# Folded cross-attention weights in f32 with 64 rows, two heads in the halves of the array, without low parts

## The chip, the cores and the metric

One core of a Trainium2 chip. The metric is the time of one execution in device microseconds (us). Engines: PE is TensorE (matmuls), PEld its weight loads, ACT is ScalarE, DVE is VectorE, POOL is GpSimd, SP is SyncE, which issues the loads. Before the change: 2785.42 us, the median of three runs (2780.9 to 2786.5).

## What is computed

Four attention stages on 8 sequences of 256 tokens with 128 features, all of them with a context of 64 rows of 64 features per sequence. The third is a decoder of six layers; each has 16-head self-attention, 16-head cross-attention to the context and a feed-forward part. The cross-attention of one layer, for the normalised input `tn` and the context `s`:

```python
kv = s @ kv_w;  k, v = split(kv);  q = tn @ q_w          # 16 heads of 64
scores = einsum("bhqd,bhkd->bhqk", q, k) / 8, masked
o = einsum("bhqk,bhkd->bhqd", softmax(scores), v)
t = reshape(o) @ o_w + o_b + t
```

The first stage is a cross-attention with 16 heads of 8 features and is done by the same functions, as layer -1.

## The kernel before

**Folding.** Per head, G = Wk Wq^T (64 x 128) and H = Wv Wo (64 x 128) are made once per layer (`gh`, 16 heads in two halves for G and two for H; `h0` makes H of layer -1). The context then meets G in C = G^T s^T (`cm`) and H in V' = s H (`vt`), so that scores are `tn` C (`cs`) and the output is the weights times V' (`co`). Work goes in groups of 512 tokens, which are two sequences: four groups `g` per layer. The document calls one pair (l, g) with l >= 0 a block; there are 24.

**High and low parts.** Many matmuls take float32r operands, and a value is kept as a cast high part and a low part (value minus high part). G and H are stored with the high part in rows 0 to 63 and the low part in rows 64 to 127, both of the same 64 numbers (`twice` in `gh`). The context is there as mHH and uHH (its cast, twice) and mLL and uLL (the low part, twice). So one head's product of 128 rows takes two matmuls.

**cm** (line 677): four steps c = 0..3 per block, each with four heads in one PSUM bank, eight matmuls of 128 columns; ScalarE casts the bank into C_hi (line 1047), VectorE subtracts it into C_lo (line 1280), which frees the bank. **vt** (line 712): two steps, each for one order of the two sequences, with four matmuls of 512 columns in two banks, copied out by ScalarE (line 1071) and VectorE (line 1299).

**Order.** `schedule()` writes one list of steps; every engine takes its part of each step in the order of that list and waits for semaphores. The self-attention goes in units of a pair of heads and a sequence: `qk`, `v`, `sc` (scores, line 848), `ex`, `nm` (GpSimd, line 1664), `tu` (transposes, line 860), `va` (line 879), `op` (line 893). Chains of steps of the cross-attention, layer norms (`ln_a` to `ln_d`) and feed-forward (`ff1`, line 922; `ff2`, line 931) go beside it, one piece at each tick. In `cross`, the layer norm and the four `cm` steps advance in the same ticks. In one block the list reads, shortened to what a reader needs:

```
ln_c(2,g-1) ln_b(1,g) cm0 | tu nm op | ln_n cm1 | qk | ln_d(2,g-1) ln_c(1,g) cm2
| v sc sc ex va | cm3 nm v | tu ex | ff1 ff1 ln_d(1,g) | tu nm op | ff1 ff1 vt0 | qk | vt1 | sc sc ex va ff2 cs
```

**PSUM.** Eight banks stand in a line (`Banks`). A step takes the first and puts it back at the end at once; the next taker waits for the last reader of the one before (`free`). `out` holds one bank for a whole group, so seven go round. `cm` takes 1 bank, `vt` 2, `v` 1, `sc` 2 per unit, `va` 1, `tu` 2, `qk` 2, `ff1` 1, `ln_d` 1, `gh` 2.

**Before layer 0** the list has `u` (high and low parts of the context), `wm` and `h0`, and the output gate `og_*` with `og_p` (high and low parts of the masked context). All of them wait for the group of loads `ld_in`.

Of the kernel before, what the change touches and what calls it, by code (L numbers as in the profile page):

```python
# [166 lines left out]
def schedule():  # L167
# [102 lines left out]
    def folded(l, g):  # L270
        for c in range(4):
            yield [("cm", l, g, c)]
# [23 lines left out]
    def output_gate():  # L296
        yield [("og_a",), ("og_x", 0)]
        for g in range(NG):
            yield [("og_s", g)]
            yield [("og_r", g)] + ([("og_x", g + 1)] if g + 1 < NG else [("og_g",)])  # L300
        yield [("og_m",)]
        yield [("og_p",)]
# [21 lines left out]
    add("u", 0)  # L324
    add("u", 1)
# [7 lines left out]
    for par in range(2):  # L333
        add("h0", par, 0)
        add("h0", par, 1)
        tick()
# [108 lines left out]
def decoder_kernel(nc, A, out):  # L445
# [3 lines left out]
    with ExitStack() as ctx:  # L449
# [19 lines left out]
        G = sb("G", [128, 2048], F32R)  # L469
        H = sb("H", [128, 2, 1024], F32R)  # L470
# [3 lines left out]
        uHH = sb("uHH", [128, NG, 3 * NCTX], F32R)  # L474
        uLL = sb("uLL", [128, NG, 3 * NCTX], F32R)
        mHH = sb("mHH", [128, CK], F32R)
        mLL = sb("mLL", [128, CK], F32R)
# [58 lines left out]
        cm_raw = workf[:, TOK:TOK + CK]  # L536
        ctxT, v1 = ptf[:, 0:CK], ptf[:, CK:2 * CK]
        ctx_pairs = ctxT.rearrange("p (a k) -> p a k", a=NG)
# [38 lines left out]
        def C_bank(ps):  # L577


            return ps[:, :].rearrange("p (c s k) -> p c s k", c=2, s=4)  # L580

        def C_part(C, c):
            return C[:, 2 * c:2 * c + 2, :, :].rearrange("p c s k -> p (c s k)")
# [27 lines left out]
        def tensor(pe):  # L611
# [68 lines left out]
            def cm(l, g, c):  # L680
                ps, before = banks.take("cm", l, g, c, free=("dve_cm", l, g, c))
                on.wait_ge(*at(*before))
                if l >= 0:
                    on.wait_ge(*at("dve_gh", l, "G", 1, 1))
                    on.wait_ge(*at("pool_m"))
                else:
                    on.wait_ge(*at("dve_k0"))
                    on.wait_ge(*at("dve_wm", c // 2, 4 * (c % 2) + 2))
                    on.wait_ge(*at("pool_wm", c // 2, 4 * (c % 2) + 3))
                s = slice(128 * g, 128 * g + 128)  # L690
                for h in range(4 * c, 4 * c + 4):
                    par, hp = h % 2, h // 2
                    o = C_bank(ps)[:, hp % 2, 1:3, :] if par else C_bank(ps)[:, hp % 2, 0:4:3, :]
                    if l >= 0:
                        w = G[:, 1024 * par + 128 * hp:1024 * par + 128 * hp + 128]
                        pe.matmul(o, w, mHH[:, s].rearrange("p (b k) -> p b k", b=2), start=True, stop=False)
                        m = pe.matmul(o, w, mLL[:, s].rearrange("p (b k) -> p b k", b=2), start=False, stop=True)
                    else:
                        m = pe.matmul(o, WMq[:, 128 * h:128 * h + 128], kT0[:, s].rearrange("p (b k) -> p b k", b=2), start=True, stop=True)
                m.then_inc(up("pe_cm", l, g, c), 1)  # L700

            def h0(par, half):
                ps, before = banks.take("h0", par, half, free=("dve_h0", par, half))
                on.wait_ge(*at(*before))
                on.wait_ge(*at("pool_wm", 2 + par, 7))
                on.wait_ge(*at("dve_wm", 2 + par, 6))
                c = 1024 * par + 512 * half
                for twice in range(2):
                    m = pe.matmul(ps[64 * twice:64 * twice + 64, :], small("wv0"), WMo[:, c:c + 512], start=True, stop=True)
                m.then_inc(up("pe_h0", par, half), 1)  # L710

            def vt(l, g, par):
                on.wait_ge(*at("pool_u", 1))
                u = slice(NCTX * par, NCTX * par + 2 * NCTX)
                for half in range(2):
                    ps, before = banks.take("vt", l, g, par, half, free=("act_vt" if half else "dve_vt", l, g, par, 1))
                    on.wait_ge(*at(*before))
                    on.wait_ge(*(at("dve_gh", l, "H", par, half) if l >= 0 else at("dve_h0", par, half)))
                    r = H[:, par, 512 * half:512 * half + 512]
# [26 lines left out]
            def co(l, g, i, *_):  # L746
                ps, before = banks.take("co", l, g, i, free=("dve_co", l, g, i))
                on.wait_ge(*at(*before))
                on.wait_ge(*at("act_vt", l, g, 1, 1))
                on.wait_ge(*at("dve_vt", l, g, 1, 1))  # L750
                for hp in range(NHP):
                    on.wait_ge(*at("act_ct", l, g, i, hp // 4))
                    m = pe.matmul(ps[:, 0:DM], cpt[:, 128 * hp:128 * hp + 128], Vp[:, i // 2, hp, :], start=hp == 0, stop=hp == NHP - 1)  # L753
# [144 lines left out]
            def gh(l, what, half):  # L898
                qw, kw, vw_, o = stage[:, 0:1024], stage[:, 1024:1536], stage[:, 1536:2048], stage[:, 0:1024]
                lhs, rhs = (kw, qw) if what == "G" else (vw_, o)  # L900
                pair = []
                for par in range(2):
                    ps, before = banks.take("gh", l, what, par, half, free=("dve_gh", l, what, par, half))
                    on.wait_ge(*at(*before))
                    pair.append(ps)
                on.wait_ge(*(at("ld_cross", l) if what == "G" else at("ld_out", l)))
                for c in range(4):
                    hp = 4 * half + c
                    for twice in range(2):
                        for par in range(2):  # L910
                            p = slice(64 * par, 64 * par + 64)
                            m = pe.matmul(pair[par][64 * twice:64 * twice + 64, 128 * c:128 * c + 128], lhs[p, 64 * hp:64 * hp + 64],
                                          rhs[p, 128 * hp:128 * hp + 128], start=True, stop=True)
                            if c == 3 and twice:
                                m.then_inc(up("pe_gh", l, what, par, half), 1)
# [77 lines left out]
        def scalar(act):  # L993
# [18 lines left out]
            def u(i):  # L1012
                on.wait_ge(*at("ld_in"))
                dst, src = ((slice(0, 128), slice(0, 128)), (slice(128, 192), slice(0, 64)))[i]
                act.copy(uHH[:, :, dst], ctx_pairs[:, :, src]).then_inc(up("act_u", i), 1)

# [24 lines left out]
            def og_p():  # L1041
                on.wait_ge(*at("dve_m", 2))
                act.copy(mHH[:, :], cm_raw).then_inc(up("act_m"), 1)

            def cm(l, g, c):
                on.wait_ge(*at("pe_cm", l, g, c))
                act.copy(C_part(C_hi, c), banks.at("cm", l, g, c)[:, :]).then_inc(up("act_cm", l, g, c), 1)

            def h0(par, half):
                on.wait_ge(*at("pe_h0", par, half))  # L1050
                act.copy(H[:, par, 512 * half:512 * half + 512], banks.at("h0", par, half)[:, :]).then_inc(up("act_h0", par, half), 1)

# [13 lines left out]
            def vt(l, g, par):  # L1066
                on.wait_ge(*at("pe_vt", l, g, par, 1))
                ps = banks.at("vt", l, g, par, 1)
                for i in range(2):
                    p, b = slice(64 * i, 64 * i + 64), (i + par) % 2  # L1070
                    act.copy(Vp[p, b, 4:8, :], ps[p, :].rearrange("p (h d) -> p h d", h=4)).then_inc(up("act_vt", l, g, par, i), 1)
# [86 lines left out]
            def gh(l, what, half):  # L1158
                for par in range(2):
                    a = 1024 * par + 512 * half  # L1160
                    dst = G[:, a:a + 512] if what == "G" else H[:, par, 512 * half:512 * half + 512]
                    on.wait_ge(*at("pe_gh", l, what, par, half))
                    act.copy(dst, banks.at("gh", l, what, par, half)[:, :]).then_inc(up("act_gh", l, what, par, half), 1)
# [21 lines left out]
            do = dict(begin=begin, kv=kv, tn_x=tn_x, u=u, eg_a=eg_a, eg_b=eg_b, og_s=og_s, og_g=og_g, og_p=og_p, cm=cm, h0=h0, sw=sw,  # L1185
# [6 lines left out]
        def vector(dve):  # L1192
# [70 lines left out]
            def og_m():  # L1263
# [5 lines left out]
                dve.tensor_tensor(cm_raw, ctxT, m01, ALU.mult).then_inc(up("dve_m", 2), 1)  # L1269
# [8 lines left out]
            def cm(l, g, c):  # L1278
# [3 lines left out]
            def h0(par, half):  # L1282
                on.wait_ge(*at("act_h0", par, half))
# [590 lines left out]
```

## Time and profile before

| | |
|---|---|
| median of three runs | 2785.42 us |
| the profiled execution | 2782.86 us |
| its span, first to last instruction | 2781.0 us |
| mean granted TensorE clock | 0.974 of full speed |
| PE busy | 2589.8 us, 93% |
| DVE busy | 2166.6 us, 78% |
| ACT busy | 1898.8 us, 68% |
| POOL busy | 1494.9 us, 54% |
| chain that ended last, by engine | PE 56%, DVE 22%, POOL 14%, ACT 4% |

Durations of matmuls are pipelined, so what one costs is read from the start of one to the start of the next. A line of a timeline is: start, us until the last of it ended, engine, line, operation, output<-inputs, rows*columns, count, and in brackets the idle time of the engine before it with what ended it.

### The profile page before, as it was taken

Reading aid. Unit: us, or ns where it says so; the run is one execution under the profiler, and the core shown is the slowest. Engines: PE = TensorE matmul, PEld = TensorE weight load, DVE = VectorE, ACT = ScalarE, POOL = GpSimd, SP = SyncE. Lnnn points to the kernel's source line nnn. Section 1 sums busy time; section 2 is a strip of 40 time slices with the busy share of each in tenths; the row PEclk is TensorE's granted clock in tenths of the full one; section 3 lists DMA queues with packets and bytes.
Section 4 is the critical chain, followed back from the end, with each engine's and each line's share of the span. In section 5 each row is a group of like instructions: output and inputs, shape, how many; then the busy total and the mean of one; then the engine's idle time right before and its main releaser. Section 6 shows DMA issues by size and latency. Waiting matters only on the chain.

```text
span 2781.0 us, 56496 instructions
## 1 busy us (share of the span) xinstructions
PE 2589.8 (93%) x20794; PEld 2102.3 (76%) x20794; DVE 2166.6 (78%) x6547; ACT 1898.8 (68%) x5209; POOL 1494.9 (54%) x1579
## 2 busy tenths in 40 slices
PE   6579989999999999999999999999999999999985
PEld 3467767877877877887787787887887787787774
DVE  3667887887887887887788887788787788788764
ACT  3346766777777777777777777777777777776742
POOL 4335455665555565565565565575465565564542
PEclk7779999999999999999999999999999999999988
DMA  2000000000000000000000000000000000000000
GB/s 95 19 1 16 9 18 8 2 28 7 9 25 1 2 28 14 2 25 1 1 32 10 2 25 1 2 31 10 10 17 1 1 32 17 10 1 5 1 5 8
DMA packets 20306, 37.13 MB, mean 13 GB/s; under 512 B 2176, under 2 KB 9216, under 8 KB 19904
## 3 DMA queue, kind: packets, MB, share of 16 engines
q1 hardware_dynamic: 20032, 33.53, 3.8%
q8 instruction: 166, 2.72, 0.4%
q14 instruction: 108, 0.88, 0.1%
HBM read 32.47 MB, written 1.05 MB: 12 GB/s over the span
## 4 chain that ended last, share of the span: by engine, by line
PE 56%; DVE 22%; POOL 14%; ACT 4%; issue 2%; DMA 0%; SPq 0%; POOLq 0%; DVEq 0%
PE ps L879 7%; PE ps L860 7%; PE ps L848 6%; POOL work L1664 6%; PE ps L753 6%; DVE work L1460 5%; PE ps L616 4%; PE ps L893 4%; PE ps L618 4%; PE ps L617 4%; PE ps L931 3%; PE ps L743 3%; DVE lnbuf L1377 3%; PE ps L922 3%; POOL cwork L1600 3%
## 5 line engine op out<-in xcount | busy, mean ns | idle before, releaser
L1664 POOL TENSOR_TENSOR work<-work,rden 128x512 f32<-128x512 f32 x768 | 780.8, 1040 | 410.5 <-DVE rden L1466 410.5
L1146 ACT ACTIVATE work<-work,nmx 128x256 f32<-128x256 f32 x1536 | 762.6, 500 | 312.2 <-DVE nmx L1460 312.2
L1460 DVE CUSTOM_DVE_ANT_0 work<-ps,maskb,rowscale 128x256 f32<-128x256 f32 x1536 | 633.5, 478 | 27.6 <-PE ps L848 26.9
L860 PE MATMUL ps<-ident,work 128*128 128x128 f32 x3072 | 393.3, 274 | 6.5 <-DVE nmx L1460 3.3
L879 PE MATMUL ps<-pt,V 128*64 128x256 f32 x3072 | 376.5, 387 | 8.5 <-DVE qk_lo L1439 4.7
L860 PEld LDWEIGHTS ps<-ident,work 128*128 128x128 f32 x3072 | 345.9, 141 | 44.1 <-DVE nmx L1460 10.4
L1600 POOL TENSOR_TENSOR cwork<-cwork,cmx 128x1024 f32<-128x1024 f32 x94 | 178.9, 1903 | 305.1 <-DVE cmx L1317 304.8
L1439 DVE TENSOR_TENSOR qk_lo<-ps,qk_hi 128x512 fp32r<-128x512 f32 x384 | 251.1, 684 | 114.3 <-ACT qk_hi L1132 114.1
L1605 POOL TENSOR_TENSOR cwork<-cwork,crec 128x1024 f32<-128x1024 f32 x106 | 201.8, 1903 | 196.7 <-DVE crec L1331 196.5
L1470 DVE COPY pt<-ps 128x512 f32<-128x512 f32 x384 | 256.8, 678 | 50.9 <-PE ps L860 50.0
L879 PEld LDWEIGHTS ps<-pt,V 128*64 128x64 f32 x3072 | 204.5, 137 | 119.7 <-DVE qk_lo L1439 7.7
L1146 ACT ACTIVATION_READ_ACCUMULATOR work<-work,nmx 128x1 f32 x1536 | 291.9, 190 | 0.0
L1152 ACT COPY pt<-ps 128x512 f32<-128x512 f32 x384 | 222.8, 580 | 91.0 <-PE ps L860 90.7
L848 PE MATMUL ps<-qk_hi 64*128 64x256 f32 x1536 | 245.6, 310 | 22.2 <-ACT pt L1152 15.9
L1132 ACT CAST qk_hi<-ps 128x512 fp32r<-128x512 f32 x384 | 215.0, 589 | 60.5 <-PE ps L618 51.8
L753 PEld LDWEIGHTS ps<-Vp,cpt 128*128 128x128 f32 x1792 | 213.4, 194 | 18.0 <-issue 14.8
L753 PE MATMUL ps<-Vp,cpt 128*128 128x128 f32 x1792 | 224.0, 279 | 3.1 <-ACT cpt L1081 3.0
L848 PEld LDWEIGHTS ps<-qk_hi 64*128 64x128 f32 x1536 | 149.3, 185 | 98.7 <-issue 94.0
L848 PE MATMUL ps<-qk_lo,qk_hi 64*128 64x256 f32 x1536 | 221.7, 278 | 0.0
L848 PE MATMUL ps<-qk_hi,qk_lo 64*128 64x256 f32 x1536 | 221.4, 277 | 0.0
L1076 ACT ACTIVATE cwork<-cwork 128x1024 f32<-128x1024 f32 x106 | 112.3, 1059 | 143.3 <-POOL cwork L1600 118.8
L893 PE MATMUL ps<-wo,oT 128*128 128x128 f32 x1536 | 205.4, 277 | 3.6 <-ACT oT L1156 3.6
(223 smaller groups left out, 5543.9 us busy)
## 6 DMA issues: line engine op xcount, KB each, us to landing
wo<-in_wo SPq DMA_DIRECT2D x12, 256.0 KB, 2.8
stage<-in_cqT SPq DMA_DIRECT2D x6, 512.0 KB, 3.6
stage<-in_co SPq DMA_DIRECT2D x6, 512.0 KB, 3.5
w<-in_w SPq DMA_DIRECT2D x12, 256.0 KB, 2.8
stage<-in_wv SPq DMA_DIRECT2D x5, 512.0 KB, 5.3
stage<-in_wq SPq DMA_DIRECT2D x10, 256.0 KB, 3.7
stage<-in_wk SPq DMA_DIRECT2D x10, 256.0 KB, 4.3
wo<-in_mask SPq DMA_DIRECT2D x8, 256.0 KB, 2.7
```

Source lines behind the costliest of these rows:

```text
L753: m = pe.matmul(ps[:, 0:DM], cpt[:, 128 * hp:128 * hp + 128], Vp[:, i // 2, hp, :], start=hp == 0, stop=hp == NHP - 1)
L848: m = pe.matmul(pair[h][:, 256 * a:256 * a + 256], ql[p, hp % 2, 0, q], kl[p, hp % 2, 1, k], start=i == 0, stop=i == 2)
L860: m = pe.transpose(ps[:, 256 * kt + 128 * a:256 * kt + 128 * a + 128], P4[:, a, h, 128 * kt:128 * kt + 128], ident[:, :])
L879: m = pe.matmul(ps[64 * h:64 * h + 64, SEQ * b:SEQ * b + SEQ], V[:, 2 * b + kt, e], T[:, 512 * h + 256 * kt:512 * h + 256 * kt + 256], sta ...
L893: m = pe.matmul(ps[:, c], oT[:, c], wo[:, hp, :], start=hp == 0 and a == 0, stop=hp == NHP - 1 and a == GT - 1)
L1146: e = act.activation(P4[:, a, h, :], P4[:, a, h, :], ACT.Exp, bias=nmx[:, x, c:c + 1], scale=-1.0, accum_out=den[:, x, c:c + 1])
L1152: act.copy(T_of(l, u)[:, 0:512], banks.at("tu", l, u, 0)[:, :]).then_inc(up("act_tu", l, u), 1)
L1439: dve.tensor_tensor(qk_lo[:, hp % 2, i, :], ps[:, :], f(qk_hi[:, hp % 2, i, :]), ALU.subtract).then_inc(up("dve_qk", l, g, hp, i), 1)
L1460: k = dve.tensor_tensor_reduce(P4[:, a, h, :], ps[:, 256 * a:256 * a + 256], maskb[:, n, :], rowscale[:, n:n + 1], BIG, ALU.add, ALU.min, ...
L1470: dve.tensor_copy(T_of(l, u)[:, 512:1024], banks.at("tu", l, u, 1)[:, :]).then_inc(up("dve_tu", l, u), 1)
L1600: pool.tensor_tensor(P3, P3, cmx[:, x, :].unsqueeze(2).to_broadcast([128, NH, NCTX]), ALU.subtract).then_inc(up("pool_cs", l, g, i), 1)
L1664: pool.tensor_tensor(P4[:, a, :, :], P4[:, a, :, :], r, ALU.mult).then_inc(up("pool_nm", l, u, a), 1)
```

## The change

G and H are kept once, in f32, two heads in the two halves of the rows: `gh` makes 8 calls per half instead of 16, in one bank, and ScalarE copies the bank; no subtraction. The context is not split: `ctx_m` is the masked context, `ctx_u` a context that is loaded with the two sequences in one order in rows 0 to 63 and in the other in rows 64 to 127. `cm` becomes two steps of eight heads, with two banks, one for even and one for odd heads, in the list at the places of the first and the third of the four, with nothing at those of the second and fourth. Each `vt` step has two matmuls, one in each half of the rows. `u`, `og_p` and VectorE's part of `gh` and `h0` go.

```diff
     def folded(l, g):
-        for c in range(4):
-            yield [("cm", l, g, c)]
+        for half in range(2):
+            yield [("cm", l, g, half)]
+            yield []
...
-        G = sb("G", [128, 2048], F32R)
-        H = sb("H", [128, 2, 1024], F32R)
+        G = sb("G", [128, 1024])
+        H = sb("H", [128, 1024])
...
-            def cm(l, g, c):
-                ps, before = banks.take("cm", l, g, c, free=("dve_cm", l, g, c))
-                on.wait_ge(*at(*before))
+            def cm(l, g, half):
+                pair = []
+                for par in range(2):
+                    ps, before = banks.take("cm", l, g, half, par, free=("dve_cm", l, g, half, par))
+                    on.wait_ge(*at(*before))
+                    pair.append(ps)
...
+                for c in range(4):
+                    hp = 4 * half + c
+                    for par in range(2):
+                        o = pair[par][:, 128 * c:128 * c + 128]
+                        if l >= 0:
+                            p = slice(64 * par, 64 * par + 64)
+                            mm = pe.matmul(o, G[p, 128 * hp:128 * hp + 128], ctx_m[p, s], start=True, stop=True)
...
-                    pe.matmul(ps[:, :], uHH[:, g, u], r, start=True, stop=False)
-                    pe.matmul(ps[:, :], uLL[:, g, u], r, start=False, stop=True).then_inc(up("pe_vt", l, g, par, half), 1)
+                for par in range(2):
+                    p = slice(64 * par, 64 * par + 64)
+                    mm = pe.matmul(pair[par][:, :], ctx_u[p, 128 * g:128 * g + 128], H[p, 512 * half:512 * half + 512], start=True, stop=True)
...
-                on.wait_ge(*at("dve_cm", l, g, 3))
                 for half in range(2):
+                    on.wait_ge(*at("dve_cm", l, g, half, 1))
                     ps, before = banks.take("cs", l, g, i, half, free=("dve_cs", l, g, i, half))
...
-            def cm(l, g, c):
-                on.wait_ge(*at("act_cm", l, g, c))
-                dve.tensor_tensor(C_part(C_lo, c), banks.at("cm", l, g, c)[:, :], f(C_part(C_hi, c)), ALU.subtract).then_inc(up("dve_cm", l, g, c), 1)
+            def cm(l, g, half):
+                for par in range(2):
+                    on.wait_ge(*at("act_cm", l, g, half, par))
+                    ps = C_bank(banks.at("cm", l, g, half, par))
+                    dve.tensor_tensor(C_part(C_lo, half, par), ps, f(C_part(C_hi, half, par)), ALU.subtract).then_inc(up("dve_cm", l, g, half, par), 1)
...
-            def gh(l, what, half):
-                for par in range(2):
-                    a = 1024 * par + 512 * half
-                    dst = G[64:128, a:a + 512] if what == "G" else H[64:128, par, 512 * half:512 * half + 512]
-                    on.wait_ge(*at("act_gh", l, what, par, half))
-                    ps = banks.at("gh", l, what, par, half)
-                    dve.tensor_tensor(dst, ps[64:128, :], f(dst), ALU.subtract).then_inc(up("dve_gh", l, what, par, half), 1)
...
+                for i in range(2):
+                    sp.dma_start(ctx_u[64 * i:64 * i + 64, :], A["ctx_pairs"][i]).then_inc(up("ld_in", by=16), 16)
```

## Rows read from the trace of the kernel before

**Rows 1.** Windows: stretch, its length, PE busy (records), PE clock, DMA share, GB/s.

```profile
1100.00:1500.00 400.00, 391.55 (x3220) 1.00 0.04 12
```

**Rows 2.** Sums of waits: who <- for whom, us in all, times, longest.

```profile
PE ps L696 <- DVE C_lo L1280: 15.0, 22, 2.9
```

**Rows 3.** Chain of waits through one block: start, us, engine, output, line.

```profile
1266.88 0.69 DVE C_lo L1280
...
1268.33 2.04 POOL work L1664 x2
...
1271.84 1.12 DVE lnbuf L1377 x4
1272.95 0.61 DVE C_lo L1280
...
1273.61 0.33 PE ps L696
...
1293.49 0.70 DVE cwork L1315
```

**Rows 4.** Timelines of ScalarE and TensorE in that block, around the wait.

```profile
1266.28 0.57 ACT L1047 CAST C_hi<-ps 128x512 fp32r<-128x512 f32 x1
...
1271.08 1.95 PE L879 MATMUL ps<-pt,V 128*64 128x256 f32 x16
1273.61 0.33 PE L696 MATMUL ps<-mHH,G 128*128 128x128 f32 x1 [0.59 <-DVE C_lo L1280]
...
1274.56 0.45 PE L616 MATMUL ps<-wv_hi,tn_hi 128*128 128x512 f32 x1
...
1275.30 1.03 PE L860 MATMUL ps<-ident,work 128*128 128x128 f32 x8
```

**Rows 5.** TensorE's timeline at the end: f32 matmuls of 64 rows in both halves.

```profile
2734.78 0.72 PE L977 MATMUL ps<-hT 64*128 64x128 f32 x8
2735.43 2.05 PE L753 MATMUL ps<-Vp,cpt 128*128 128x128 f32 x16
```

**Rows 6.** TensorE's timeline from `sc` over `va` and `v` to `tu`.

```profile
1256.80 0.38 PE L848 MATMUL ps<-qk_hi 64*128 64x256 f32 x2
1257.02 0.28 PE L848 MATMUL ps<-qk_lo,qk_hi 64*128 64x256 f32 x2
1257.13 0.28 PE L848 MATMUL ps<-qk_hi,qk_lo 64*128 64x256 f32 x2
...
1258.41 1.95 PE L879 MATMUL ps<-pt,V 128*64 128x256 f32 x16
1260.29 0.50 PE L616 MATMUL ps<-wv_hi,tn_hi 128*128 128x512 f32 x1
...
1261.10 1.03 PE L860 MATMUL ps<-ident,work 128*128 128x128 f32 x8
```

**Rows 7.** TensorE's timeline: second half of `ff1`, second `vt`, the step behind it.

```profile
1280.09 1.88 PE L922 MATMUL ps<-lnbuf,w 128*128 128x512 f32 x4
...
1284.12 0.39 PE L720 MATMUL ps<-H,uHH 128*128 128x512 f32 x1
...
1285.12 0.39 PE L848 MATMUL ps<-qk_hi 64*128 64x256 f32 x2
```

**Rows 8.** TensorE's timeline beside `gh` of layer 3.

```profile
1510.05 0.51 PE L616 MATMUL ps<-C_hi,tn_hi 128*128 128x512 f32 x1 [0.79 <-DVE G L1487]
```

**Rows 9.** Timelines of SyncE and TensorE at the start.

```profile
2.39 0.58 SPq L1682 DMA_DIRECT2D hmask<-in_hmask  x1
...
37.15 5.95 PE L709 MATMUL ps<-Vp,hT 128*64 128x512 f32 x15
```

**Rows 10.** Windows around idle TensorE, columns as in rows 1.

```profile
450.60:454.00 3.40, 1.69 (x16) 1.00 0.00 0
...
2556.60:2560.05 3.45, 1.70 (x24) 1.00 0.27 76
2560.05:2563.50 3.45, 3.45 (x19) 0.51 0.02 5
```

More of the change, by code:

```diff
@@ L332, in schedule @@
         tick()
-    for par in range(2):
-        add("h0", par, 0)
-        add("h0", par, 1)
+    for half in range(2):
+        add("h0", half)
         tick()
@@ L686, in cm @@
                 else:
                     on.wait_ge(*at("dve_k0"))
-                    on.wait_ge(*at("dve_wm", c // 2, 4 * (c % 2) + 2))
-                    on.wait_ge(*at("pool_wm", c // 2, 4 * (c % 2) + 3))
+                    on.wait_ge(*at("dve_wm", half, 6))
+                    on.wait_ge(*at("pool_wm", half, 7))
                 s = slice(128 * g, 128 * g + 128)
[L691 to L699, printed above, removed]
@@ L700, in cm @@
-                m.then_inc(up("pe_cm", l, g, c), 1)
-            def h0(par, half):
-                ps, before = banks.take("h0", par, half, free=("dve_h0", par, half))
-                on.wait_ge(*at(*before))
[L705 to L716, printed above, removed]
-                    on.wait_ge(*at(*before))
-                    on.wait_ge(*(at("dve_gh", l, "H", par, half) if l >= 0 else at("dve_h0", par, half)))
-                    r = H[:, par, 512 * half:512 * half + 512]
-                    pe.matmul(ps[:, :], uHH[:, g, u], r, start=True, stop=False)
-                    pe.matmul(ps[:, :], uLL[:, g, u], r, start=False, stop=True).then_inc(up("pe_vt", l, g, par, half), 1)
+                for c in range(4):
[5 more added lines that the diff above has]
+                            mm = pe.matmul(o, G[p, 128 * hp:128 * hp + 128], ctx_m[p, s], start=True, stop=True)
+                        else:
+                            h = 2 * hp + par
+                            mm = pe.matmul(o, WMq[:, 128 * h:128 * h + 128], kT0[:, s], start=True, stop=True)
+                        if c == 3:
+                            mm.then_inc(up("pe_cm", l, g, half, par), 1)
@@ new lines, in h0 @@
+            def h0(half):
+                ps, before = banks.take("h0", half, free=("act_gh", -1, "H", half))
+                on.wait_ge(*at(*before))
+                c = slice(512 * half, 512 * half + 512)
+                for par in range(2):
+                    on.wait_ge(*at("pool_wm", 2 + par, 7))
+                    on.wait_ge(*at("dve_wm", 2 + par, 6))
+                for par in range(2):
+                    mm = pe.matmul(ps[64 * par:64 * par + 64, :], small("wv0"), WMo[:, 1024 * par + 512 * half:1024 * par + 512 * half + 512],
+                                   start=True, stop=True)
+                mm.then_inc(up("pe_gh", -1, "H", half), 1)
@@ new lines, in vt @@
+            def vt(l, g, half):
+                on.wait_ge(*at("ld_in"))
+                on.wait_ge(*at("act_gh", l, "H", half))
+                pair = []
+                for par in range(2):
+                    ps, before = banks.take("vt", l, g, half, par, free=("act_vt" if par else "dve_vt", l, g, half, 1))
+                    on.wait_ge(*at(*before))
+                    pair.append(ps)
+                for par in range(2):
+                    p = slice(64 * par, 64 * par + 64)
+                    mm = pe.matmul(pair[par][:, :], ctx_u[p, 128 * g:128 * g + 128], H[p, 512 * half:512 * half + 512], start=True, stop=True)
+                    mm.then_inc(up("pe_vt", l, g, half, par), 1)
@@ L900, in gh @@
                 lhs, rhs = (kw, qw) if what == "G" else (vw_, o)
[L901 to L905, printed above, removed]
+                ps, before = banks.take("gh", l, what, half, free=("act_gh", l, what, half))
+                on.wait_ge(*at(*before))
                 on.wait_ge(*(at("ld_cross", l) if what == "G" else at("ld_out", l)))
@@ L908, in gh @@
                     hp = 4 * half + c
[L909 to L915, printed above, removed]
+                    for par in range(2):
+                        p = slice(64 * par, 64 * par + 64)
+                        mm = pe.matmul(ps[p, 128 * c:128 * c + 128], lhs[p, 64 * hp:64 * hp + 64], rhs[p, 128 * hp:128 * hp + 128],
+                                       start=True, stop=True)
+                mm.then_inc(up("pe_gh", l, what, half), 1)
             def ff1(l, g, c, j):
@@ L1039, in og_g, with h0 @@
                 act.preload_act_table_set("natural_log_exp_and_others")
-            def og_p():
-                on.wait_ge(*at("dve_m", 2))
-                act.copy(mHH[:, :], cm_raw).then_inc(up("act_m"), 1)
-            def cm(l, g, c):
[L1046 to L1051, printed above, removed]
+            def cm(l, g, half):
+                for par in range(2):
+                    on.wait_ge(*at("pe_cm", l, g, half, par))
+                    act.copy(C_part(C_hi, half, par), C_bank(banks.at("cm", l, g, half, par))).then_inc(up("act_cm", l, g, half, par), 1)
+            def h0(half):
+                on.wait_ge(*at("pe_gh", -1, "H", half))
+                act.copy(H[:, 512 * half:512 * half + 512], banks.at("h0", half)[:, :]).then_inc(up("act_gh", -1, "H", half), 1)
             def sw(l, half):
@@ L1064, in wv, with vt @@
                 act.copy(wv_hi[:, 512 * half:512 * half + 512], raw_v(l, half)).then_inc(up("act_wv", l, half), 1)
-            def vt(l, g, par):
-                on.wait_ge(*at("pe_vt", l, g, par, 1))
-                ps = banks.at("vt", l, g, par, 1)
+            def vt(l, g, half):
+                on.wait_ge(*at("pe_vt", l, g, half, 1))
+                ps = banks.at("vt", l, g, half, 1)
                 for i in range(2):
-                    p, b = slice(64 * i, 64 * i + 64), (i + par) % 2
-                    act.copy(Vp[p, b, 4:8, :], ps[p, :].rearrange("p (h d) -> p h d", h=4)).then_inc(up("act_vt", l, g, par, i), 1)
+                    p = slice(64 * i, 64 * i + 64)
+                    act.copy(Vp[p, 1 - i, 4 * half:4 * half + 4, :], ps[p, :].rearrange("p (h d) -> p h d", h=4)).then_inc(up("act_vt", l, g, half, i), 1)
             def ce(l, g, i):
@@ L1158, in gh @@
             def gh(l, what, half):
-                for par in range(2):
-                    a = 1024 * par + 512 * half
-                    dst = G[:, a:a + 512] if what == "G" else H[:, par, 512 * half:512 * half + 512]
-                    on.wait_ge(*at("pe_gh", l, what, par, half))
-                    act.copy(dst, banks.at("gh", l, what, par, half)[:, :]).then_inc(up("act_gh", l, what, par, half), 1)
+                dst = (G if what == "G" else H)[:, 512 * half:512 * half + 512]
+                on.wait_ge(*at("pe_gh", l, what, half))
+                act.copy(dst, banks.at("gh", l, what, half)[:, :]).then_inc(up("act_gh", l, what, half), 1)
             def ff1(l, g, c, j):
@@ L1276, in wm, with cm @@
                         dve.tensor_scalar(dst, src, hmask[:, h:h + 1], None, ALU.mult).then_inc(up("dve_wm", i, c), 1)
-            def cm(l, g, c):
-                on.wait_ge(*at("act_cm", l, g, c))
-                dve.tensor_tensor(C_part(C_lo, c), banks.at("cm", l, g, c)[:, :], f(C_part(C_hi, c)), ALU.subtract).then_inc(up("dve_cm", l, g, c), 1)
-            def h0(par, half):
-                on.wait_ge(*at("act_h0", par, half))
-                dst = H[64:128, par, 512 * half:512 * half + 512]
-                dve.tensor_tensor(dst, banks.at("h0", par, half)[64:128, :], f(dst), ALU.subtract).then_inc(up("dve_h0", par, half), 1)
+            def cm(l, g, half):
+                for par in range(2):
+                    on.wait_ge(*at("act_cm", l, g, half, par))
+                    ps = C_bank(banks.at("cm", l, g, half, par))
+                    dve.tensor_tensor(C_part(C_lo, half, par), ps, f(C_part(C_hi, half, par)), ALU.subtract).then_inc(up("dve_cm", l, g, half, par), 1)
             def sm_b(i):
@@ L1292, in sm_b, with vt @@
                 dve.tensor_scalar(r, r, 0.0, -0.125, ALU.is_equal, ALU.mult).then_inc(up("dve_sm", i, 1), 1)
[L1294 to L1296 removed]
+            def vt(l, g, half):
+                on.wait_ge(*at("pe_vt", l, g, half, 0))
+                ps = banks.at("vt", l, g, half, 0)
                 for i in range(2):
[L1298 to L1299 removed]
+                    p = slice(64 * i, 64 * i + 64)
+                    dve.tensor_copy(Vp[p, i, 4 * half:4 * half + 4, :], ps[p, :].rearrange("p (h d) -> p h d", h=4)).then_inc(up("dve_vt", l, g, half, i), 1)
             def cs(l, g, i):
@@ L1733, in ld_out @@
             def ld_out(l):
-                for par in range(2):
-                    on.wait_ge(*at("pe_gh", l, "G", par, 1))
+                on.wait_ge(*at("pe_gh", l, "G", 1))
                 sp.dma_start(stage[:, 0:1024], A["co"][l]).then_inc(up("ld_out", l, by=16), 16)
@@ L1747, in ld_self @@
                 else:
-                    for par in range(2):
-                        on.wait_ge(*at("pe_gh", l - 1, "H", par, 1))
+                    on.wait_ge(*at("pe_gh", l - 1, "H", 1))
                     sp.dma_start(stage[:, 0:1024], A["wv"][l]).then_inc(up("ld_wv", l, by=16), 16)
@@ L1758, in ld_last @@
             def ld_last():
-                for par in range(2):
-                    on.wait_ge(*at("pe_gh", NLAYER - 1, "H", par, 1))
+                on.wait_ge(*at("pe_gh", NLAYER - 1, "H", 1))
                 sp.dma_start(ctx3, A["ctxT"]).then_inc(up("ld_last", 0, by=16), 16)
```

58 lines of the change are left out of this document (17 added, 41 removed).

## The prediction

> **What bounds the kernel now.** I read the windows first, then the sums of waits, then the chain of waits through one block and TensorE's timeline beside it. In the windows the reader is to see TensorE at 391.6 of 400 us and at full clock [rows 1]: it looks like the whole bound, so that work taken from it would come back one to one. The sums of waits say otherwise at one place: 22 times TensorE waits for the subtraction C_lo before a `cm` step [rows 2]. There are 24 blocks (l >= 0, g), so it is one wait per block and nearly every block has it. The chain shows what it means [rows 3]: up to 1273.6 the work that ends last is on ScalarE, VectorE and GpSimd, TensorE is ahead of it; from 1273.61 to 1293.49 it is TensorE alone, without a pause. TensorE's lead is therefore handed back once in each block, at the subtraction that ends at 1273.57, and only what TensorE does behind that point counts.
>
> **Why it waits there.** `out` holds one of the eight banks, seven go round in order. Between the third and the fourth `cm` step `v` takes one, the two `sc` four, `va` one; the fourth `cm` is the seventh take and gets the bank of the third. That one is freed by VectorE's subtraction, which stands behind `ln_c` in VectorE's order. So TensorE does `sc` and, from 1271.08, `va`, and then idles 0.59 us until 1273.61 [rows 4].
>
> **The change, part by part.** I follow the block at 1256 to 1294.
>
> 1. *cm in halves, before the sync point.* Before, a step is eight matmuls in 0.9 us (the fourth lies between 1273.61 and 1274.56 [rows 4]). Now a half is 16 records of 64 rows in pairs. The nearest row is L977, f32, 64x128, 128 columns: eight records take 0.65 us to the next step's start [rows 5]. At 0.107 a pair that is 0.43 and 0.22 for going into and out of the half-array form, so a `cm` half costs 8 x 0.107 + 0.22 = 1.08 us, two 2.2 against 3.7 us. Bounds: if pairs did not overlap, 1.93 a half (the 16 records by themselves 1.71); at the least 0.86. All four stand before the sync point, where TensorE waits anyhow, so I count nothing for the gain. Cover: TensorE would have to come later than VectorE, and with these sizes it comes 2.4 us earlier (point 3).
>
> 2. *VectorE before the sync point.* Where one C_lo subtraction stood (1266.88 [rows 3]) there are now two, for both banks of the first half. ScalarE's second cast follows the one of 1266.28 [rows 4] and ends about 1267.4, so it does not hold the second subtraction up. Behind them on VectorE stand the copy of `tu` and the reciprocal for `nm`, then GpSimd's two products (1268.33) and its Newton steps, then `ln_c` (1271.84), then the second half's subtractions. In the chain each waits for the one before, so all come 0.61 us later (1272.95 to 1273.56 is the length of one that follows another [rows 3]): the first subtraction of the second half ends at 1274.18 instead of 1273.57. The subtraction of `cm` 1 was not in the chain, its loss gains nothing. Bounds 0.5 and 0.75 us (strided output, price not in the trace, nearest row the contiguous one).
>
> 3. *What waits at the sync point.* All four banks of `cm` are now taken before `sc`. Counted on from the second half's first bank: its second, `v`, four of `sc`; the next take, the seventh, is `va`. So `va` waits for the subtraction, where before it had been done by then. TensorE restarts at 1274.22 with `va` (1.88, 1258.41 to 1260.29) and `v` behind it (0.81, 1260.29 to 1261.10 [rows 6]), 2.69 us until `tu`. Before it restarted at 1273.61 with `cm` 3 and `v` and reached `tu` at 1275.30, 1.69 us [rows 4]. Cost 1.00 and the 0.61 of point 2: `tu` and everything behind it is 1.61 us later. Queued behind `va` are `v`, `tu`, `ff1`, `op`, `vt`, `qk`, `sc`, `ff2` and `cs`, the whole stretch to 1293.49. VectorE loses its fourth C_lo there and has slack. Bounds: 0.9 if half the subtraction is hidden and the re-entry costs nothing, 2.0 if the mode change costs more.
>
> 4. *vt.* Four matmuls at 0.23 us (the step is 1.00 us, 1284.12 to 1285.12 [rows 7]) become two pairs of 512 f32 columns. Four records of that size take 1.72 us one after the other (`ff1`, L922 x4, 1.88 with the tail [rows 7]), so a pair of rows 0.43 and a step 0.86 + 0.22. The first `vt` of a block, between `ff1` and `qk`, pays for both ends and for the slower start of the step behind it (1.08 + 0.11 + some 0.05 = 1.24 against 4 x 0.23 = 0.93: +0.3); the second runs into `sc`, which has the same form: 0. Both stand behind the sync point: +0.3 us. Bounds -0.1 and, without overlap, +1.9.
>
> 5. *gh.* Half the calls, but two instead of four lie beside each other, so eight slots as before: 0 on TensorE. 48 subtractions of about 0.69 and 24 casts go; they lie beside TensorE's work. At one place per layer boundary they do not: `cs` waits 0.79 us for the subtraction of G [rows 8] and will find its bank free. -0.8 x 5 = -4 us; bounds 0 and -8.
>
> 6. *Start.* Two more loads are issued ahead of the first matmul, which waits for all of this group: 0.58 us each as the row of `hmask` [rows 9], +1.2. Half of `h0` goes (15 of its 16 records take 5.95 us at the low clock [rows 9]), about -3, and low parts on GpSimd in front of the first mask steps, about -1. Together -2.5 us; bounds -6 and +2.
>
> In the Trainium skill, page "TensorEngine Tiling", section "Tiling Modes, Key Properties", a change of tiling mode drains TensorE. The rows agree: `sc` needs 0.22 us before its second pair and 0.11 before its third [rows 6]. Were a drain 0.16 us at each end of the first `vt` instead of 0.11, the sum would rise by 22 x 0.1 = 2 us.
>
> 7. *Clock.* After the first half TensorE idles about 1.4 us (the second half needs both banks of the first), after `sc`, which ends at about 1271.8, another 2.4. Where 1.75 us between `sc` pairs were idle, the next stretch had a clock of 0.51 [rows 10]; with 1.7 us idle beside `va`, 450.60 to 454.00, the clock stayed at 1.00. I expect the low level (1.2 GHz) after the sync point in about half of the blocks, and there 3.4 us at 0.51 with TensorE in the chain, 1.5 us lost: 22 x 0.5 x 1.5 = +16. Bounds 0 and 33.
>
> **Sum.** 22 blocks x (1.61 + 0.3) = +42; the first block has no such wait and the last lies differently, 0 for both. 42 - 4 - 2.5 + 16 = +51.5. The profiled execution took 2782.9 us (span 2781.0), 2.5 below the median 2785.4, well inside the three runs. 2782.9 + 51.5 = **2834 us**. Its own range: per block 1.5 to 2.2 (33 to 48), clock 8 to 28, rest -9 to -3: 2815 to 2856.
>
> **Rivals.**
> *No drop of the clock* (0.22): as above without point 7, 2818 us. For it: the full clock held from 450.60 on with 1.7 us idle.
> *TensorE is the bound after all* (0.12), the other side: the mechanism is the bank of the second half's first pair. If it is free before `sc` ends, at about 1271.8, nothing waits and less work is less time: 24 x (3.7 - 2.2 - 0.3) = -29, with points 5 and 6 2747 us. It decides from there: VectorE would have to be 2.4 us earlier than I place it. For it [rows 1]; against it the 22 waits, and that the change puts a subtraction in front of `ln_c` and takes none from the chain. In the Trainium skill "TensorEngine Tiling", "PSUM Bottleneck", says that tiling speeds up TensorE and not the emptying of PSUM; by that rule this rival falls.
> *Row halves do not overlap in f32* (0.06), the change then does not do what it says: `cm` as long as before, no long idle time and no drop of the clock, but `vt` +1.1 and +0.8: 22 x 3.5 = +77, less 6.5: 2853 us. Against it L977.
> *The gains and the sync cancel* (0.05): `va` is not late because another bank is free; within 0.2% of 2785.
>
> **How the numbers follow.** Forecast 0.55, rivals as given. This kernel's runs tell about 0.2%, 5.6 us, from no change. Faster 0.12, same 0.05, slower 0.83. The range reaches from 2800 (below the case without the drop) to 2856 (the case without overlap); what is left out is the faster rival, no change, and a little above.
>
> **What would show it.** The records of `cm` (l >= 0) in pairs that start together, 0.107 us from pair to pair (1). Two C_lo in a row ahead of the `tu` copy, `ln_c` 0.6 us later against the `cm` before it (2). A wait of `va` (L879) for C_lo, about 2.4 us, 22 times, in place of the 15 us at `cm` (3). `vt` in 0.43 steps (4). No wait of `cs` for G (5). Low clock between 1.0 and 0.5 through the middle of the run, where it is 1.00 now (7). A period from block to block of 102 to 104.5 us. I am wrong if `va` does not wait, or if TensorE's busy time falls and the period with it.

## The result, and the profile after

The changed kernel takes 2815.9 us (median of four runs, 2814.7 to 2818.0) against 2783.2 us (2780.5 to 2786.5) before: ratio 1.0118, 95% interval 1.0100 to 1.0135. It is slower by 32.8 us; 2834 us was forecast, with a range of 2800 to 2856. The profiled execution took 2816.3 us, its span is 2814.0 against 2781.0 us, so the traces have 33.0 us between them.

**Less work, longer time.** TensorE's window of the same stretch as [rows 1], with the same columns:

```profile
1100.00:1500.00 400.00, 380.16 (x3130) 1.00 0.04 12
```

TensorE is busy for 380.2 of 400 us instead of 391.6. In the whole execution it is busy for 2569.4 us, where it was 2589.8: it has less to do, and it waits more. For whom, the sums of waits of after say (us in all, times, longest), where [rows 2] had one line of 15.0 us:

```profile
PE ps L881 <- DVE C_lo L1269: 52.0, 22, 5.3
...
PE ps L693 <- DVE C_lo L1269: 28.1, 21, 1.3
```

L881 is `va`, L693 is `cm`. Both wait for the subtraction C_lo: `va` 2.4 us at each of 22 places, the second `cm` half 1.3 us at each of 21.

**One block.** TensorE's timeline of after in the block of [rows 4 and 6]; the reader is to look for the idle time in brackets:

```profile
1268.00 1.95 PE L881 MATMUL ps<-pt,V 128*64 128x256 f32 x16
...
1271.66 1.16 PE L693 MATMUL ps<-ctx_m,G 64*128 64x128 f32 x16
1272.75 1.09 PE L862 MATMUL ps<-ident,work 128*128 128x128 f32 x8
...
1277.91 1.16 PE L693 MATMUL ps<-ctx_m,G 64*128 64x128 f32 x16 [1.34 <-DVE C_lo L1269]
1279.00 0.50 PE L609 MATMUL ps<-wv_hi,tn_hi 128*128 128x512 f32 x1
...
1283.81 1.95 PE L881 MATMUL ps<-pt,V 128*64 128x256 f32 x16 [2.22 <-DVE C_lo L1269]
1285.69 0.50 PE L609 MATMUL ps<-wv_hi,tn_hi 128*128 128x512 f32 x1
...
1286.49 1.03 PE L862 MATMUL ps<-ident,work 128*128 128x128 f32 x8
...
1298.23 1.95 PE L881 MATMUL ps<-pt,V 128*64 128x256 f32 x16
```

And VectorE's timeline of after beside it (x2 are the two subtractions of a half):

```profile
1276.47 1.29 DVE L1269 TENSOR_TENSOR C_lo<-ps,C_hi 128x512 fp32r<-128x512 f32 x2 [1.08 <-ACT C_hi L1036]
1277.68 0.68 DVE L1454 COPY pt<-ps 128x512 f32<-128x512 f32 x1
1278.28 0.17 DVE L1450 RECIPROCAL rden<-den 128x4 f32<-128x4 f32 x1
1278.36 1.26 DVE L1423 TENSOR_TENSOR qk_lo<-ps,qk_hi 128x512 fp32r<-128x512 f32 x2
1282.04 1.12 DVE L1361 TENSOR_SCALAR lnbuf<-t,mv 128x128 f32<-128x128 f32 x4 [2.42 <-POOL mv L1585]
1283.08 1.28 DVE L1269 TENSOR_TENSOR C_lo<-ps,C_hi 128x512 fp32r<-128x512 f32 x2
```

The first subtraction of the second half ends at 1283.76 and releases `va`. VectorE itself stood idle for 2.42 us just before, ahead of `ln_c` (L1361), which waited for GpSimd; the subtractions are queued behind it.

The `va` that ends the block, in the timeline of before:

```profile
1287.04 1.95 PE L879 MATMUL ps<-pt,V 128*64 128x256 f32 x16
```

The three `va` of before start at 1258.41, 1271.08 and 1287.04, those of after at 1268.00, 1283.81 and 1298.23: later by 9.59, 12.73 and 11.19. The middle one loses 3.14 us, and 1.54 come back until the next, since the fourth `cm` with its wait no longer follows it. Net: +1.60 us per block. Of 21 blocks from the third on, 16 show these two steps within 0.03 us; in five the 1.54 does not come back, and there the granted clock fell. One of the five, at a layer boundary, in the windows of after, columns as above, and in its timeline:

```profile
1489.00:1495.00 6.00, 5.34 (x28) 0.72 0.04 11
```

```profile
1489.66 2.46 PE L881 MATMUL ps<-pt,V 128*64 128x256 f32 x16 [2.23 <-DVE C_lo L1269]
1492.05 0.80 PE L609 MATMUL ps<-wv_hi,tn_hi 128*128 128x512 f32 x1
1492.64 0.63 PE L610 MATMUL ps<-wv_lo,tn_hi 128*128 128x512 f32 x1
```

**gh.** `cs` at a layer boundary, answering to [rows 8]. Before, the second half of `cs` starts 1.19 us after the last matmul of the first half, in after 0.24 us: it follows without a wait. First the timeline of before, whose next line is that of [rows 8], then that of after:

```profile
1508.86 0.40 PE L618 MATMUL ps<-C_hi,tn_lo 128*128 128x512 f32 x1
```

```profile
1524.60 0.39 PE L611 MATMUL ps<-C_hi,tn_lo 128*128 128x512 f32 x1
1524.84 0.40 PE L609 MATMUL ps<-C_hi,tn_hi 128*128 128x512 f32 x1
```

### The profile page after: what moved, and what is told of

The parts are those of the page before. It is cut to its first block, busy times and chain, and to the rows that moved or that the text cites. A ratio compares the mean times of both kernels' runs of the same rounds, so it can differ in the third digit from the quotient of the medians.

```text
span 2814.0 us, 55686 instructions
## 1 busy us (share of the span) xinstructions
PE 2569.4 (91%) x20402; PEld 2043.1 (73%) x20402; DVE 2131.9 (76%) x6495; ACT 1895.7 (67%) x5180; POOL 1492.9 (53%) x1576
## 3 DMA queue, kind: packets, MB, share of 16 engines
q8 instruction: 164, 2.69, 0.4%
## 4 chain that ended last, share of the span: by engine, by line
PE 58%; DVE 22%; POOL 13%; ACT 5%; issue 2%; DMA 0%; SPq 0%; POOLq 0%; DVEq 0%
PE ps L881 9%; PE ps L862 7%; PE ps L850 6%; PE ps L755 6%; POOL work L1631 5%; DVE work L1444 5%; PE ps L609 4%; PE ps L895 4%; PE ps L611 4%; PE ps L610 4%; PE ps L745 3%; PE ps L928 3%; PE ps L919 3%; DVE lnbuf L1361 3%; POOL cwork L1567 3%
## 5 line engine op out<-in xcount | busy, mean ns | idle before, releaser
L881 PE MATMUL ps<-pt,V 128*64 128x256 f32 x3072 | 382.6, 392 | 60.2 <-DVE C_lo L1269 52.0
L881 PEld LDWEIGHTS ps<-pt,V 128*64 128x64 f32 x3072 | 206.8, 138 | 175.3 <-DVE C_lo L1269 56.7
L755 PEld LDWEIGHTS ps<-Vp,cpt 128*128 128x128 f32 x1792 | 213.6, 194 | 18.5 <-issue 14.4
```

What stands on the lines that cost most here:

```text
L881: m = pe.matmul(ps[64 * h:64 * h + 64, SEQ * b:SEQ * b + SEQ], V[:, 2 * b + kt, e], T[:, 512 * h + 256 * kt:512 * h + 256 * kt + 256], sta ...
```

## The experiments

The theory: the loss comes from the place of the second half's subtractions in VectorE's order, and from the bank that `va` takes. The main rival: the f32 matmuls of 64 rows cost it. Ratios are to the kernel before on the same chip. "Step per block" is, as above, how much later `va` comes from one block to the next against the kernel before.

**e1_half1_first.** In the changed kernel the second `cm` half goes ahead of `ln_c` in its step.

```diff
-            yield from beside(layer_norm(l, 1, g), [[]] + list(folded(l, g)))
+            for steps in beside(layer_norm(l, 1, g), [[]] + list(folded(l, g))):
+                yield sorted(steps, key=lambda s: s[0] != "cm" or s[3] != 1)
```

> The changed kernel, with the second cm half (its cast and its two subtractions C_lo too) ahead of ln_c in the order of the step instead of behind it; nothing else. Theory (the cost is the wait of va for the C_lo subtraction, which stands behind ln_c on VectorE): the subtractions then run in VectorE's 2.42 us idle time ahead of ln_c, the 22 waits of va of 2.36 us each go, TensorE restarts up to 2.4 us earlier in each block: 2816 - 22 x 2.4 = 2763 us; if VectorE's next steps (only 1.2 us earlier) are late next, 2816 - 22 x 1.2 = 2790 us. Rival (the f32 row-half instructions themselves are dearer on TensorE, the wait is slack that something else would fill): 2816 us, unchanged within 6.

Measured: 2760.2 us, ratio 0.9924 (0.9909 to 0.9939). VectorE's and TensorE's timelines of this kernel in the same block:

```profile
1261.35 1.29 DVE L1270 TENSOR_TENSOR C_lo<-ps,C_hi 128x512 fp32r<-128x512 f32 x2
1263.70 1.11 DVE L1362 TENSOR_SCALAR lnbuf<-t,mv 128x128 f32<-128x128 f32 x4 [1.06 <-POOL mv L1586]
```

```profile
1263.17 1.95 PE L882 MATMUL ps<-pt,V 128*64 128x256 f32 x16
```

The subtractions lie in VectorE's idle time, `ln_c` waits for GpSimd as before, `va` waits for nothing. Per block `va` gains 2.06 us against after, 45 us in 22 blocks, and the falls of the clock behind `va` do not come, which is worth 8.8 us (e8). That is 54 of the 56 us between the two times, by two neighbours in a list that change places; no matmul was touched. The rival falls; so does the worry that VectorE's next steps would be late.

**e2_order_only.** The kernel before with the new order alone.

```diff
-        for c in range(4):
-            yield [("cm", l, g, c)]
+        for half in range(2):
+            yield [("cm", l, g, 2 * half), ("cm", l, g, 2 * half + 1)]
+            yield []
```

> The kernel before with the new order alone: its four cm steps two and two, the pairs where the halves of the changed kernel stand; the arithmetic (low parts, 128 rows, fp32r) is that of before. Theory (place and banks cost, not the arithmetic): va waits for C_lo in 22 blocks, 1.5 to 2.4 us each, the period from block to block rises by 1.6 us: 2783 + 22 x 1.6 = 2818 us. Rival (f32, half rows and the form changes of cm and vt cost it): no wait at va, 2783 us within 6.

Measured: 2817.1 us, ratio 1.0129 (1.0113 to 1.0146), as slow as the whole change. Its sum of waits, with L880 for `va`:

```profile
PE ps L880 <- DVE C_lo L1281: 51.0, 22, 4.4
```

The order makes the loss, with the old arithmetic. Per block `va` loses 3.13 us as in after, but gets 1.83 back instead of 1.54: the old `vt` is 0.3 us shorter than the new one. That the two times are so close is in part chance: in the profile of e2 the clock fell behind `va` in seven blocks, not five, and its `cs` still waits for G.

**e3_v_ahead.** In the changed kernel the `v` behind the second half goes ahead of it, so that `va` takes the bank of that `v`.

```diff
+    for i, (one, two) in enumerate(zip(plan, plan[1:])):
+        if one[0] == "cm" and one[1] >= 0 and one[3] == 1 and two[0] == "v":
+            plan[i], plan[i + 1] = two, one
```

> The changed kernel with the v step that follows the second cm half put ahead of it (all engines). Seven banks go round, so va then takes the bank of this v, which ScalarE frees early, and the next v takes the bank that C_lo frees. Theory (point 3, who gets the bank decides): va (1.88 us) runs in the idle time and only v waits, 22 x 1.88 = 41 us: 2816 - 41 = 2775 us; the wait for C_lo stands at the v behind va, about 0.5 us each. Rival (TensorE waits there for VectorE's data whatever the bank): 2816 us within 6.

Measured: 2786.5 us, ratio 1.0018 (1.0009 to 1.0027). Of 41 us 29 came, and of these some 9 are the falls of the clock, which this kernel does not have behind `va`; per block `va` gains 0.87 us against after. TensorE's timeline of this kernel:

```profile
1271.42 1.95 PE L884 MATMUL ps<-pt,V 128*64 128x256 f32 x16
1274.45 0.50 PE L612 MATMUL ps<-wv_hi,tn_hi 128*128 128x512 f32 x1 [1.08 <-DVE C_lo L1272]
...
1275.26 1.25 PE L865 MATMUL ps<-ident,work 128*128 128x128 f32 x8
1276.66 1.98 PE L922 MATMUL ps<-lnbuf,w 128*128 128x512 f32 x4 [0.15 <-DVE nmx L1447]
...
1286.70 0.28 PE L853 MATMUL ps<-qk_hi,qk_lo 64*128 64x256 f32 x2
1287.10 0.38 PE L853 MATMUL ps<-qk_hi 64*128 64x256 f32 x2
```

`va` runs in the idle time, as the theory says: the bank decides who waits. But VectorE still does the subtractions behind `ln_c`, and its softmax steps (L1447) come after them. TensorE, earlier now, meets them: `tu` to the next `va` takes 12.73 us (1275.26 to 1287.99) against 11.74 in after (1286.49 to 1298.23). Of this 1.0 us, 0.5 lies between `tu` and `ff1` (1.40 us instead of 0.87), with the wait for L1447, and 0.3 is a pause between two pairs of `sc`, which start 0.40 us apart (1286.70 to 1287.10) instead of 0.12. So about 1 of the 1.88 us turned into smaller waits. The size I gave was wrong, since I had counted only the next thing on TensorE.

**e4_second_later.** In the changed kernel the second subtraction of the first half goes behind the copy of `tu` and the reciprocal, as a step `cm_b` of VectorE alone.

```diff
-                for par in range(2):
+                for par in pars or (range(2) if half or l < 0 else (0,)):
...
+            plan.insert(j + 1 if plan[j][0] == "nm" else j, ("cm_b", *plan[i][1:]))
```

> The changed kernel with one VectorE instruction moved: the second C_lo subtraction of the first half behind the copy of tu and the reciprocal for nm instead of ahead of them. Theory (point 2, the chain copy, reciprocal, nm, mv, ln_c, C_lo is 0.61 us longer by it): 22 x 0.61 = 13.4 us back, 2802.5 us, the wait of va from 2.36 to about 1.75 us. Rival (the chain hangs on another step, the cast C_hi or the statistics): 2816 us within 4.

Measured: 2800.9 us, ratio 1.0063 (1.0040 to 1.0086), close to 2802.5, but by another sum. The four runs lie between 2790.5 and 2804.3 us, with mean granted clocks from 0.970 down to 0.962; the profile is that of the slowest. In it the second half waits longer for the later bank, and behind that wait the clock fell in 16 of the 21 blocks from the third on. Window and timeline of this kernel:

```profile
1277.00:1281.00 4.00, 3.42 (x19) 0.57 0.00 0
```

```profile
1277.58 2.08 PE L697 MATMUL ps<-ctx_m,G 64*128 64x128 f32 x16 [2.00 <-DVE C_lo L1276]
...
1282.74 1.95 PE L885 MATMUL ps<-pt,V 128*64 128x256 f32 x16
```

At the low level `cm` takes 2.0 us instead of 1.1, and `sc` then ends later than the subtraction: `va` is 0.06 to 0.16 us earlier per block than in after, no more. In the five blocks at full clock it is 0.60 earlier, which is point 2's 0.61. Most of the 12 us between the two profiles is the five falls of the clock behind `va` in after, which this kernel does not have (5 x 1.55 us). With other mean clocks the other runs will have another sum; they were not traced.

**e5_before_first, e7_before_third_first, e6_both_first.** The same exchange in the kernel before, with the first and third `cm` step ahead of `ln_b` and `ln_c` (e5) or with the third alone (e7), and in the changed kernel with both halves (e6). The remarks in the diff name the runs.

```diff
-            yield from beside(layer_norm(l, 1, g), [[]] + list(folded(l, g)))
+            for steps in beside(layer_norm(l, 1, g), [[]] + list(folded(l, g))):
+                yield sorted(steps, key=lambda s: s[0] != "cm")                    # e5, e6
+                yield sorted(steps, key=lambda s: s[0] != "cm" or s[3] != 2)       # e7
```

> The kernel before with its first and third cm steps ahead of ln_b and ln_c of their own step (order within the step alone). Theory (TensorE waits there only because C_lo stands behind the layer norm; with that wait gone TensorE's own work is the bound): the 22 waits at the fourth cm go, faster than 2783: 2760 to 2770 us, and slower than the changed kernel in the same order by what cm, vt and gh then cost on TensorE, (3.7 - 2.2 - 0.3) us x 24 + 7 = 36 us. Rival (the new arithmetic is worth nothing even there, another engine bounds): the same time as the changed kernel in that order.

> The kernel before with its third cm step alone ahead of ln_c: the same edit as in the run with the second half of the changed kernel ahead (2760 us). Theory: the wait of 0.59 us at the fourth cm goes, 22 x 0.6 = 13 us, 2770 us; the arithmetic of the change is then worth some 10 us of TensorE. Rival (the change's arithmetic carries the gain of that run): 2783 us within 6.

> The changed kernel with both cm halves ahead of ln_b and ln_c of their own step. Theory (what is left in the order with only the second half ahead is the 1.3 us wait of the second half for the bank of the first, 21 times): the first half's subtractions come 1 us earlier, that wait goes too, 2760 - 21 x 1.3 = 2733 us. Rival (another wait takes its place: va needs the copies of tu, or VectorE's statistics are late by the two subtractions ahead of them): 2760 us within 6, or slower.

Measured: e5 2755.5 us, ratio 0.9904 (0.9887 to 0.9921); e7 2765.9 us, 0.9944 (0.9929 to 0.9958); e6 2736.5 us, 0.9837 (0.9823 to 0.9852), the fastest of all. In e7 the step per block is -0.60, the wait of [rows 4]; in e5 -1.14; in e6 -1.53. e5 is faster than the 2760 to 2770 us that I expected: with the first step ahead too, the third `cm` also starts 0.37 us sooner behind the step before it, and of the pauses in `sc` one of 0.3 us is gone and one of 0.2 us is new. e7 against e1, the same exchange, shows the new arithmetic worth nothing per block there (-0.60 against -0.46), as the second half still waits for C_lo in e1; the 5.7 us between their times are less than the 6.7 us that the boundaries give (gh below). TensorE's windows of e5 and of e6:

```profile
1100.00:1500.00 400.00, 393.69 (x3274) 1.00 0.04 12
```

```profile
1100.00:1500.00 400.00, 393.07 (x3232) 1.00 0.04 12
```

So the arithmetic of the change is worth something once these waits for C_lo are gone: 2755.5 - 2736.5 = 19 us. I expected 36, of which 29 in the blocks. Per block 1.2 us were to come and 0.39 come through (1.53 - 1.14), 8.6 us in 22 blocks; 6.7 us come from the boundaries, and most of the rest lies before the second block. One of the sums of waits of e6 has grown, from 2.2 us in five places in e5:

```profile
PE ps L851 <- DVE qk_lo L1424: 10.4, 25, 1.7
```

`sc` (L851) now waits for VectorE's `qk_lo`, 0.4 us a block; 0.2 of it come back, in a pause between the pairs of this `sc` that e5 has and e6 has not. About 0.5 of the 0.8 that are missing is the price of `cm` itself, which I had too low: see point 1 below.

**e8_sc_twice.** The changed kernel with the two `sc` between the second half and `va` done twice: 1.42 us of extra work in TensorE's idle time.

```diff
-                for a in range(2):
+                times = 2 if u % 16 in (6, 7) and (l or g) else 1
+                for a in [a for a in range(2) for _ in range(times)]:
```

> The changed kernel with the two sc steps that stand between the second cm half and va done twice, into the same banks: 1.42 us more work for TensorE in the idle time of 2.36 us ahead of va, nothing else. Theory on the clock (the low stretches behind va in five blocks, 3.4 us at 1.2 GHz and 1.5 us lost in each, come from the idle time ahead of va): they go, 2816 - 5 x 1.5 = 2808 us, va still starts at C_lo. Rival 1 (the low stretches have another cause): 2816 us. Rival 2 (TensorE is the bound there after all): 2816 + 22 x 1.4 = 2847 us.

Measured: 2804.9 us, ratio 1.0083 (1.0068 to 1.0098): 11 us faster than the changed kernel with more to do. The sum of waits of `va` (L883) and the window that answers to 1489 to 1495 in after:

```profile
PE ps L883 <- DVE C_lo L1271: 20.0, 22, 3.8
```

```profile
1482.00:1488.00 6.00, 5.56 (x34) 1.00 0.04 11
```

`va` starts at C_lo as before, with 0.78 us of idle time instead of 2.2. Against after, `va` gains 1.50 to 1.63 us in exactly the five blocks with the low clock, 0.93 in the second block, and 0.03 us or less at this place in the others: 8.8 us. So the low clock was a cost of the idle time, and that was its size. (The two profiles also differ by 4.7 us up to the `va` of the first block, where the code is the same.)

## Why the prediction was right in sign and too long by 18 us

| term | predicted, us | measured, us |
|---|---|---|
| `tu` and all behind it later, per block | +1.61 | +1.60 |
| `vt`, per block | +0.30 | +0.30, less 0.30 for a pause that goes |
| 22 blocks | +42 | +35.2 |
| gh | -4 | -6.7 (5 x 1.34) |
| start, to the first block's `va` | -2.5 | -2.9, not settled |
| the first block, behind its `va` | 0 | -1.5 |
| the second block, beyond 1.60 and the clock | 0 | +1.2 |
| clock | +16 | +8.8 |
| behind the last `va` | 0 | -1.1 |
| sum | +51.5 | +33.0 |

**The clock was the mis-sized term.** Point 7 expected the low level behind the sync point in half of the blocks; it came in five of 21 there, and partly in the second. The price of one, 1.5 us, was right. The rival "no drop of the clock", 2818 us, lies nearer to the time, but by luck and not for its reason: the drops are there, and other terms fell short by as much. The length of the idle time did not tell how often: 2.2 us ahead of `va`, behind 1.3 us ahead of `cm`, cost the clock in five or six blocks of 22, much the same waits in e2 (51.0 us in all) in seven, 2.0 us ahead of `cm` in the profile of e4 in 16 of 21.

**A pause in the kernel before.** In `sc` behind the second `vt` of before, a timeline shows what I had not looked for:

```profile
1285.82 0.28 PE L848 MATMUL ps<-qk_hi,qk_lo 64*128 64x256 f32 x2
1286.13 0.39 PE L848 MATMUL ps<-qk_hi 64*128 64x256 f32 x2
```

One pair follows the other by 0.31 instead of 0.12 us. This `sc` takes 1.92 us to `va` (1285.12 [rows 7] to 1287.04); in e2, where TensorE comes later, 1.62 us. I took the stretch from 1273.61 to 1293.49 as TensorE alone, so that all of a delay would come through; 0.30 us of each is absorbed there. That is 22 x 0.3 = 6.6 us of the error of 18.5, and with the clock (7.2) and gh (2.7) most of it.

**Point by point.** (1) A `cm` half takes 1.09 us from its first matmul (1271.66 to 1272.75), and 1.08 was worked out from L977; 16 records in that time, where 1.71 us was the sum without overlap, show that pairs in the row halves overlap in f32. But the sum left out the way in: the step ahead of it, the same eight transposes, runs 0.97 us until `cm` starts, where it ran 0.79 us before (1261.10 [rows 6] to 1261.89). TensorE's timelines of after and of before:

```profile
1270.69 1.03 PE L862 MATMUL ps<-ident,work 128*128 128x128 f32 x8
1271.66 1.16 PE L693 MATMUL ps<-ctx_m,G 64*128 64x128 f32 x16
```

```profile
1261.89 0.31 PE L696 MATMUL ps<-mHH,G 128*128 128x128 f32 x1
```

With some 0.05 us more for the step behind it, two halves save about 1.0 us per block (from e5 to e6) and not 1.5. This had no weight for the forecast: the gain is worth nothing ahead of the wait, as counted, and e2 without it is as slow.

(2) Two C_lo in a row ahead of the `tu` copy: e4 has 0.60 us for it. (3) `va` waits for C_lo 22 times, 52.0 us in all, 2.4 each; 1283.81 to 1286.49 is 2.68 us until `tu`, 2.69 was forecast. e3 shows that the bank decides. (4) `vt` +0.30 by e2 against after.

(5) The wait of `cs` for G is gone; at five boundaries `va` gains 1.34 us instead of 0.8, and in e2, which keeps the old gh, nothing. From start to start the wait had cost more than its idle time of 0.79: 0.95 us (1.19 instead of 0.24) and 0.11 in the matmul behind it (0.34 instead of 0.23 us to the next). Another 0.25 lies in the transposes ahead of `cs` (L743, 1507.28 to 1508.32, 1.04 us; in after 0.79); why, the runs do not tell.

(6) At the first block's `va` after is 2.9 us earlier, but e8, with the same code until there, was another 4.7 us earlier; a term of 2 us can't be told from one profile of this stretch. The first block was put at nothing: its `va` does not wait, but the fourth `cm` no longer stands behind it, and the next `va` is 1.5 us earlier.

In the Trainium skill, page "TensorEngine Tiling (Array Packing)", section "PSUM Bottleneck", tiling is said to speed up TensorE but not the emptying of PSUM. The trace is in line with it, with 52.0 us of waits of `va` for the subtraction that empties the bank, but it was not the tiling that brought them: e2, whose `cm` uses all 128 rows, has 51.0 us. The remedy here was neither a faster copy nor another engine for it but its place in the queue (e1).

The rival "TensorE is the bound after all" asked for VectorE 2.4 us earlier than I placed it, and decided from there on. e1 gives it that for the second half and comes to 2760, e6 for both and comes to 2736.5; but of the 36 us that I gave for TensorE's smaller work 19 show (e5 against e6), since a `cm` half costs more than its own matmuls (point 1), and VectorE's `qk_lo` is late next.

## What to carry to other kernels

Where an engine hands its lead back at one wait in every round, work taken from it ahead of that wait is worth nothing, and a change that halves the number of its steps can cost time by moving who takes which buffer. Follow the wait to the queue of the engine that releases it, and look for idle time there just ahead of the releasing instruction: here 2.42 us on VectorE, and two steps that changed places were worth 56 us, where the whole change had cost 33. And try the order of a change without its arithmetic, and its arithmetic in the best order, before judging either.

## What the runs showed of the hardware

Filling idle time of TensorE with useless matmuls made a kernel faster: 1.42 us of repeated `sc` in each block but the first took 11 us from the changed kernel, 8.8 of them by the granted clock. Why an idle time of 2.2 us cost the clock at all four layer boundaries from 1074 on and in one of the other blocks there, while the same idle time elsewhere left it at 1.00, the runs do not tell. The boundaries alone are not the reason: in e2, with nearly the same waits, it was seven blocks, and five of them lie elsewhere.
